# Hyperbolic attention: split rows stored by part, another order of preparation, product form first in step 0

### What does this kernel compute?

```python
q, k, v = heads of layernorm(x) @ Wq.T, @ Wk.T, @ Wv.T      # (4, 16, 512, 8)
diff_sq  = max(|q|^2 + |k|^2 - 2 q.k, 0)
denom    = max((1 - |q|^2) * (1 - |k|^2), 1e-6)
distance = arccosh(max(1 + 2 * diff_sq / denom, 1))
out      = softmax(-distance) @ v
x        = x + merged(out) @ Wo.T
```

### What was edited?

The DRAM copies of q and k get the part as their outermost index, so that a part of one projection is one contiguous block of 128 rows. A step's q and k rows are ordered by part and dimension with the copies innermost, and k comes in three transfers instead of one (10 transfers a step instead of 8). SP issues the first stores of the norms ahead of the first loads of the splits. TensorE projects q and k of batch 2 before it turns x of batch 3, and ScalarE follows. In step 0 all units of the first two chunks take the product form and those of the last two the form of two roots, where forms alternated by chunk; the other steps stay as they were.

```diff
--- before.py
+++ after.py
@@ -1930,8 +1930,8 @@
     QUAD = UNITS // 2
     T_QUADS, R_QUADS = 6, 3
     CAP = 1e6
-    qx = nc.dram_tensor("hqx", [STEPS, 3, DH, HPG, SEQ], BF16).ap()
-    kx = nc.dram_tensor("hkx", [STEPS, 3, DH, HPG, SEQ], BF16).ap()
+    qx = nc.dram_tensor("hqx", [3, STEPS, DH, HPG, SEQ], BF16).ap()
+    kx = nc.dram_tensor("hkx", [3, STEPS, DH, HPG, SEQ], BF16).ap()
     nx = nc.dram_tensor("hnx", [2, STEPS, HPG, 3, SEQ], BF16).ap()
     sx = nc.dram_tensor("hsx", [2, STEPS, HPG, SROWS, SEQ], BF16).ap()
 
@@ -2049,7 +2049,7 @@
             a_copied = s.sem("a_copied")
             projected = s.sem("projected")
             added = s.sem("added")
-            LOADS = 8
+            LOADS = 10
             VALUES_AT = (23, 24, 27, 28)
             COPY_AT, TURN_AT, OUTPUT_AT = 28, 31, 31
             A_TURN_AT, PROJECT_AT, ADD_AT = 34, 38, 38
@@ -2063,10 +2063,15 @@
 
                 return (2 * n + 2) % 3
 
+            def form_of(it, p):
+
+                return (p // 2, p % 2) if it == 0 else (p % 2, p // 2)
+
             def place(n):
 
                 it, p = n // UNITS, (n % UNITS) // 2
-                return it, p % 2, 2 * (p // 2) + n % 2
+                form, half = form_of(it, p)
+                return it, form, 2 * half + n % 2
 
             def due(n, at):
 
@@ -2081,7 +2086,7 @@
                         b = n // 2
                         sp.wait_ge(lo_ready, n + 1)
                         for a in range(3):
-                            sp.dma_start(dram[G * b:G * b + G, a, :, :, :].rearrange("g d i t -> g (d i) t"), parts[:, n, a, :]).then_inc(done, 16)
+                            sp.dma_start(dram[a, G * b:G * b + G, :, :, :].rearrange("g d i t -> (g d i) t"), parts[:, n, a, :]).then_inc(done, 16)
 
                     def store_norms(part):
                         steps = (slice(0, G), slice(G, STEPS))[part]
@@ -2105,10 +2110,11 @@
                     def load_splits(it):
                         par = it % 2
                         for a in range(3):
-                            sp.dma_start(q[3 * DH * a:3 * DH * a + 3 * DH, par, :, :].rearrange("p i t -> p (i t)"),
-                                         qx[it:it + 1, a, :, :, :].rearrange("c d i t -> c d (i t)").to_broadcast([3, DH, HPG * SEQ])).then_inc(qk_loaded[par], 16)
-                        sp.dma_start(k[0:SPLIT, par, :, :].rearrange("p i t -> p (i t)"),
-                                     kx[it:it + 1, :, :, :, :].rearrange("a c d i t -> a (c d) (i t)").to_broadcast([3, 3 * DH, HPG * SEQ])).then_inc(qk_loaded[par], 16)
+                            rows = slice(3 * DH * a, 3 * DH * a + 3 * DH)
+                            sp.dma_start(q[rows, par, :, :].rearrange("p i t -> p (i t)"),
+                                         qx[a, it, :, :, :].rearrange("d (x i) t -> d x (i t)", x=1).to_broadcast([DH, 3, HPG * SEQ])).then_inc(qk_loaded[par], 16)
+                            sp.dma_start(k[rows, par, :, :].rearrange("p i t -> p (i t)"),
+                                         kx[:, it, :, :, :].rearrange("c d i t -> d c (i t)")).then_inc(qk_loaded[par], 16)
 
                     def load_norms(it):
                         par = it % 2
@@ -2129,9 +2135,9 @@
                         sp.dma_start(k[SPLIT:SPLIT + 3, par, :, :], onesd.rearrange("a (i t) -> a i t", i=1).to_broadcast([3, HPG, SEQ])).then_inc(ones_in, 16)
                     for n in range(2):
                         store_split(n, first_stored)
+                    store_norms(0)
                     sp.wait_ge(first_stored, 96)
                     load_splits(0)
-                    store_norms(0)
                     sp.wait_ge(norms_stored, 16 * NORM_STORES)
                     load_norms(0)
                     load_splits(1)
@@ -2201,13 +2207,17 @@
                         project_qk(3)
                         project_v(1)
                         head_norms(3)
+                        project_qk(4)
+                        project_qk(5)
                         turn_x(3)
-                        for b in range(2, BATCH):
-                            project_qk(2 * b)
-                            project_qk(2 * b + 1)
-                            project_v(b)
-                            head_norms(2 * b)
-                            head_norms(2 * b + 1)
+                        project_v(2)
+                        head_norms(4)
+                        head_norms(5)
+                        project_qk(6)
+                        project_qk(7)
+                        project_v(3)
+                        head_norms(6)
+                        head_norms(7)
                         pe.wait_ge(ones_in, 64)
                         pe.wait_ge(x_copied, BATCH)
                         pe.wait_ge(rest_ready, SPLITS)
@@ -2240,7 +2250,8 @@
                         mm.then_inc(side, 1)
 
                     def values(it, c):
-                        pe.wait_ge(w_ready, 2 * it + c % 2 + 1)
+                        form, half = form_of(it, c)
+                        pe.wait_ge(w_ready, 2 * it + form + 1)
                         if c == 0:
                             if it == 0:
                                 pe.wait_ge(o_clean, 1)
@@ -2248,7 +2259,7 @@
                                 pe.wait_ge(o_copied, it)
                         for i in range(HPG):
                             mm = pe.matmul(psO[32 * i:32 * i + VW, :], va[:, CH * (it // G) + c, HPG * (it % G) + i, :],
-                                           t[:, (2 * it + c % 2) % T_QUADS, 2 * (c // 2) + i // 2, SEQ * (i % 2):SEQ * (i % 2) + SEQ],
+                                           t[:, (2 * it + form) % T_QUADS, 2 * half + i // 2, SEQ * (i % 2):SEQ * (i % 2) + SEQ],
                                            start=(c == 0), stop=(c == CH - 1))
                         mm.then_inc(used, 1)
 
@@ -2402,11 +2413,11 @@
                         inverse_high(0)
                         middle(2)
                         inverse_middle(0)
+                        square_and_high(4)
                         middle(3)
-                        square_and_high(4)
-                        copy_x(3)
                         square_and_high(5)
                         middle(4)
+                        copy_x(3)
                         middle(5)
                         square_and_high(6)
                         square_and_high(7)
@@ -2502,7 +2513,7 @@
                         dve.wait_ge(side, n + 1)
                         dve.wait_ge(dpos_ready, n + 1)
                         if it >= 3:
-                            dve.wait_ge(used, CH * (it - 3) + 2 * (k // 2) + form + 1)
+                            dve.wait_ge(used, CH * (it - 3) + max(p for p in range(PAIRS) if form_of(it - 3, p) == (form, k // 2)) + 1)
                         dve.scalar_tensor_tensor(out=unit(t, n), in0=psR[:, side_slot(n), :, :].rearrange("p i t -> p (i t)"), scalar=CAP, in1=dpos[:, n % 2, :],
                                                  op0=ALU.min, op1=ALU.mult).then_inc(t_ready, 1)
 
```

### What does the profiler show before the change?

One profiled execution on the slowest core, in us unless ns is written; L12 is line 12 of the kernel. 1 busy time (PEld: TensorE's weight loads), 2 busy tenths in 40 slices (PEclk: granted clock), 3 DMA queues, 4 the chain that ended last, 5 costly groups with the idle time before them and its releaser, 6 DMA issues. The chain is left out here.

```text
span 1374.8 us, 17643 instructions
## 1 busy us (share of the span) xinstructions
PE 989.0 (72%) x5593; PEld 503.7 (37%) x5593; DVE 941.6 (68%) x2073; ACT 762.5 (55%) x986; POOL 526.4 (38%) x418
## 2 busy tenths in 40 slices
PE   5886822589999737999275678898778887346276
PEld 2552221256666436999120011111111111035266
DVE  5676598368888273445578988999999997255401
ACT  4204513226666512444153599999999999921021
POOL 0000000200000005664154887888788878100263
PEclk9998955659999857999575555555665555565597
DMA  4001000113110005664224100000010000021245
GB/s 144 0 0 28 0 0 19 67 37 98 43 36 25 9 31 175 210 210 152 76 87 139 46 23 34 35 24 23 32 38 23 23 23 0 0 64 36 56 131 140
DMA packets 59291, 80.26 MB, mean 58 GB/s; under 512 B 13185, under 2 KB 36541, under 8 KB 58945
## 3 DMA queue, kind: packets, MB, share of 16 engines
q1 hardware_dynamic: 50208, 67.33, 15.7%
q0 software_dynamic: 3968, 8.13, 2.0%
q10 hardware_dynamic: 5024, 3.67, 0.8%
HBM read 63.56 MB, written 15.34 MB: 57 GB/s over the span
## 5 line engine op out<-in xcount | busy, mean ns | idle before, releaser
L2485 POOL TENSOR_TENSOR hb_t<-hb_t,hb_r 128x512 f32<-128x512 f32 x248 | 364.3, 1507 | 70.8 <-ACT hb_r L2301 70.8
L2498 DVE TENSOR_SCALAR hb_dpos<-hb_psR 128x1024 f32<-128x1024 f32 x128 | 155.7, 1217 | 27.0 <-PE hb_psR L2229 18.5
L2250 PE MATMUL hb_psO<-hb_t,ha_va 128*9 128x512 f32 x512 | 114.8, 997 | 61.2 <-ACT hb_t L2324 61.2
L2238 PE MATMUL hb_psR<-ha_q,ha_k 20*128 20x512 bf16 x256 | 126.5, 593 | 43.2 <-DVE hb_dpos L2498 43.2
L2506 DVE SCALAR_TENSOR_TENSOR hb_t<-hb_psR,hb_dpos 128x1024 f32<-128x1024 f32 x128 | 155.1, 1212 | 0.0
L1843 ACT ACTIVATE ga_att<-ga_psB 128x512 f32<-128x512 f32 (+3 forms) x256 | 102.2, 453 | 78.2 <-PE ga_psB L1775 73.7
L1864 DVE TENSOR_REDUCE ga_nm<-ga_psA 128x1 f32<-128x128 f32 (+3 forms) x256 | 114.4, 485 | 35.8 <-PE ga_psA L1751 32.3
L2229 PE MATMUL hb_psR<-ha_q,ha_k 78*128 78x512 bf16 x256 | 127.4, 600 | 9.1 <-DMA ha_k<-hsx 4.6
L2324 ACT ACTIVATE hb_t<-hb_t 128x4096 f32<-128x4096 f32 x32 | 113.8, 3603 | 0.0
L2515 DVE SCALAR_TENSOR_TENSOR hb_r<-hb_t 128x1024 f32<-128x1024 f32 x64 | 104.9, 1638 | 0.0
L1625 POOL MEMSET ga_q<- 64x8192 bf16 x1 | 6.9, 6920 | 251.2 <-POOLq L1552 251.2
(11 more groups left out here) (469 smaller groups left out, 2233.4 us busy)
## 6 DMA issues: line engine op xcount, KB each, us to landing
m2x_e_w<-in_L_ffn_W_dram SPq DMA_DIRECT2D x78, 256.0 KB
m1x_e_w<-in_L_ffn_W_dram SPq DMA_DIRECT2D x23, 256.0 KB
ga_q<-qx SPq DMA_DIRECT2D x48, 96.0 KB
ha_q<-hqx SPq DMA_DIRECT2D x48, 96.0 KB
ha_k<-hkx SPq DMA_DIRECT2D x16, 288.0 KB
hy_fwd<-in_const_fwd_dram SPq DMA_DIRECT2D x1, 2048.0 KB
f_down<-in_L_ffn_W_dram ACTq DMA_DIRECT2D x4, 512.0 KB, 4.2
hsx<-hp_aparts SPq DMA_DIRECT2D x6, 288.0 KB, 4.6
```

Of the source, the lines that this page charges most:

```text
L2238: mm = pe.matmul(psR[:, side_slot(n), i, :], k[SIDE:SIDE + SROWS, it % 2, i0 + i, P * c:P * c + P], q[SIDE:SIDE + SROWS, it % 2, i0 + i, : ...
L2250: mm = pe.matmul(psO[32 * i:32 * i + VW, :], va[:, CH * (it // G) + c, HPG * (it % G) + i, :], t[:, (2 * it + c % 2) % T_QUADS, 2 * (c // ...
L2485: half_sum = pool.tensor_tensor(tt, tt, rr, ALU.add)
L2498: dve.tensor_scalar(dpos[:, n % 2, :], psR[:, dist_slot(n), :, :].rearrange("p i t -> p (i t)"), 0.0, None, ALU.max).then_inc(dpos_ready, 1)
```

### How long did it take before?

| what | value |
|---|---|
| median of 3 runs | 1372.44 us |
| profiled execution | 1376.86 us, span 1374.8 us |
| PE busy | 989.0 us (72%) |
| DVE busy | 941.6 us (68%) |
| ACT busy | 762.5 us (55%) |
| POOL busy | 526.4 us (38%) |
| DMA | 80.26 MB, mean 58 GB/s |

### What did the forecast say?

The prediction took ScalarE to bound the hyperbolic attention's main loop, released by the product root of step 1. Start 3.7 plus stall 4.05 gave 7.8 us, so 1372.4 - 7.8 = 1364.7 us predicted, range 1360 to 1370.

### What happened to the run time?

Run time stayed within half a per cent, down by 0.33%.

The kernel after takes 1367.12 us (median of 20 runs, 1364.41 to 1372.91), the kernel before 1373.45 us (20 runs, 1368.71 to 1378.02): 6.3 us between the medians. The ratio is 0.9967, with a 95% interval of 0.9955 to 0.9979, which is 2.9 to 6.2 us of 1373.45. The change makes the kernel a little faster.

The account below looks back on a forecast made before the run.

Parts of the forecast that it names:

- ScalarE bounds the loop, and only its release counts: Main loop, 770.60 to 1200.00 us: ScalarE busy 428.50 of 429.40 us, so only an earlier product root of step 1 helps.
- The start: Before the first distances: norm stores issued first and projections 4 and 5 moved ahead bring them 3.7 us earlier.
- The stall: VectorE's stop until 749.45 us for stores of the parts: a contiguous 128-row destination spreads wider, 4.05 us go.
- Product form first: Step 0: ScalarE gets work earlier, but inside its 16.72 us of idle time; VectorE's work is the same, gain nothing.

### Why was the prediction right?

The measured 1367.12 us lies in the forecast range of 1360 to 1370 us and 2.4 us above the forecast of 1364.7 us. Where the gain would appear was right. Why it appears was right only in part, and that one term came out to 0.1 us was luck.

**The main cause of the measured outcome is the new DRAM code.** With the layout, stores and loads put alone into the kernel before, the time was 1366.26 us (ratio 0.9934), and ScalarE's product root of step 1 came 5.95 us earlier, of 6.58 us for the whole change. With all of that taken back and the rest kept, the time was that of before (1376.58 us, ratio 0.9992).

**Within it, the order of rows inside the loads of the splits does most, once the two new orders are in.** The root came at 95.52 us from the start of the stage with all DRAM code taken back. It came at 92.48 us with only the loads' old order of rows put back (three outer rows instead of eight), at 88.97 us with only the old layout and stores put back, and at 89.18 us in the kernel after. So old stores behind new loads cost nothing, and old loads behind new stores cost 3.3 us. These are milestones of one profile each; the timed ratios, 0.9985 (0.9964 to 1.0005) with old loads and 0.9967 (0.9955 to 0.9979) in the kernel after, overlap. In the kernel before, with its old orders, loads and stores weren't changed one at a time. There the new stores also had a part in the start: the first six landed earlier, and the loads that wait for them were issued at 17.55 instead of 24.42 us.

**ScalarE bounds the loop, and only its release counts: right.** From the product root of step 1 to the last Exp, 429.4 us passed before and after, and in all ten variants that left the order on ScalarE's loop alone. Its release moved by 6.58 us, its end by 6.60 us.

**The start, 3.7 us: the size right (3.62 us) by luck, the cause wrong.** The prediction ascribed it to two changes of order: SP stores the norms first, so the norm loads are issued earlier, and TensorE projects batch 2 earlier, so the arithmetic keeps up. SP's order alone gave 1374.0 us (ratio 1.001) and the first distances at 40.91 us instead of 40.40 us, though the norm loads were issued 5.7 us earlier. TensorE's order alone gave 1373.19 us (ratio 1.0002). With both orders but the old DRAM code, TensorE waited 7.27 us for a DMA and started at 40.49 us. The step that failed was to count an earlier issue of the norm loads as an earlier start, and so to take the landing of the loads ahead of them as given. The loads of the splits had three outer rows. While they were under way, the DMA share was 0.18 to 0.20 in three of four stretches of 2 us, three engines' worth of 16, and 0.37 in the one that followed the issue of the norm loads. Over 8 us the mean was 0.23. With eight outer rows it was 0.42, and the first distances came 2.9 us earlier (36.78 against 39.66 us). The Trainium skill has the rule, on the page "DMA: Bandwidth & Descriptors", section "Rules for kernel authors": an outermost dimension of fewer than 16, such as a leading broadcast of copies, confines the whole DMA to at most so many engines. The shares of 0.18 to 0.20 with three outer rows and of 0.42 with eight agree with it; the 0.28 with four is a little above the 0.25 that four engines would give.

The order on TensorE does have a part, but only behind the new DRAM code. With that code alone in the kernel before, the first clip waited for GpSimd's last low part until 39.08 us; in the kernel after it came at 37.51 us, 1.57 us earlier. The prediction had its size from a wait of TensorE of 3.60 us. That is the idle time of the weight loads; the matmuls themselves had stood still for 1.93 us:

```profile
700.91 0.98 PE L2156 MATMUL hp_tp<-all_ident,all_xn 128*128 128x128 f32 x3 [1.93 <-DVE all_xn L2558]
```

The order on SP is of no use behind the new DRAM code, and seems to cost something. The six stores that it was to fill the wait for now land early, and the norm loads were issued at 29.51 us with the new DRAM code alone, 2.6 us before those of the kernel after. With the split loads moved back between the norm stores they were issued at 29.60 us, and the root came 2.1 us earlier than in the kernel after. The kernel after with SP's old order wasn't run.

**The stall, 4.05 us: gone, as forecast, but the spread of the stores isn't the only thing that removes it.** The stores do spread: 18 of them are issued in 8.7 us instead of 25.2 us, at a DMA share of 0.82 instead of 0.28. But with the old stores and the new loads the stall was only 0.82 us, since no slow loads stood ahead of the stores: their issue took 21.1 us, against 29.5 us and a stall of 2.70 us with old stores behind old loads. The two halves of the DRAM code overlap here: either removes most of the stall.

**Product form first, forecast at nothing: it costs 0.93 us.** With alternating forms put back VectorE took 50.74 us from its first clip to the release of ScalarE, in the kernel after 51.67 us, with two products of step 1 at 2.05 and 1.79 us instead of 1.41 and 1.26. The prediction counted instructions and took their lengths as fixed. What lengthens the two isn't settled.

**The sum.** By milestones, 3.62 us at the first clip, 4.05 us of stall, less 1.09 us by which VectorE's work from the first clip to the root grew (51.67 against 50.58 us without the stall), nearly all of it the product form: 6.58 us. The forecast of 7.8 us lacks this last term. By parts of the change, the DRAM code gave 5.95 us, the orders behind it 1.57 us, and product form first took 0.93 us. The last addition of the stage moved by 5.77 us, inside the 2.9 to 6.2 us of the timed runs; the 0.83 us between 6.60 and 5.77 are 24 matmuls behind the last Exp that took 4.59 us instead of 3.76 us, at the lower of TensorE's two clocks for longer. This tail took 8.1 to 10.95 us in the profiles of the variants, so a gain of 1 us at the root can be hidden in a single execution.

### What carries over to other kernels?

Read the DMA share of a stretch against the outermost dimension of the transfers in it. A flat 0.19 or 0.28 with three or four outer rows was the sign here that another order of the same rows would make the transfer wider; the new order cost nothing but two more loads a step. When a wait ends with a DMA, ask what is in flight ahead of the transfer that is named: here an earlier issue bought nothing while narrow and large loads stood ahead. And where one engine is saturated from some instruction on, two things count: what releases that instruction, and which later work can be done in the idle time ahead of it. Moving one Ln and one Exp there brought the last Exp 3.6 us forward.

### What did the runs show of the hardware?

- Stretches with loads of 96 KB and three outer rows under way ran at a DMA share of 0.18 to 0.20 and 67 to 74 GB/s (one at 0.37 and 128 GB/s, behind the issue of other loads), with eight outer rows of the same bytes at 0.42 to 0.46 and 125 to 132 GB/s, stores with four outer rows at 0.28 and 100 GB/s, stores to a contiguous block of 128 rows at 0.82 and 270 GB/s.
- A slow queue is seen at the issuer: the first two stores behind narrow loads took 6.49 us to issue, three stores of the same form behind wide loads 1.72 us.
- A named releaser can mislead: the trace put TensorE's wait down to the load of 80 KB issued last, 8.2 us before the matmul in the worst case. Changing only the larger loads issued ahead of it brought the first distances 2.9 us forward. Whether those landed late themselves or held up the small one isn't shown.
- The same product of 128x1024 f32 on VectorE took 1.21 to 2.24 us in one stage, and 1.22 us also while GpSimd added throughout; the reason isn't shown.
- TensorE's clock moved the end of the stage by itself: eight matmuls took 2.07 us at a granted clock of 0.50 and 1.16 us at 1.00.
